# Overflow instances of a mixture-of-experts layer run beside ordinary experts, unit by unit

## The diff under test

An overflow instance no longer has a place of its own in the order. Overflow instances 9, 10 and 11 (as they are now numbered) run beside the ordinary experts 2, 4 and 6: behind each ordinary gate/up unit stands one overflow unit. The down quarters of the overflow instance follow in the next ordinary expert, behind its units 3, 4, 7 and 8. Overflow chunks have a ring of three buffers of their own (guo), overflow down weights a ring of two (wdo), overflow activations a buffer of their own (hTo). The down weights of overflow instances are gathered from the bfloat16 copy, one indirect DMA per quarter in place of four. Room for the buffers comes from hTs, which is stored to DRAM (HSD) once it is complete and fetched back after the last overflow down quarter. Gathers, scatters and loads of the shared down weights change their places in GpSimd's order. The diff, cut to its core:

```diff
-ORDER = [0, 1, 2, 8, 3, 4, 9, 5, 6, 10, 7]
+BESIDE = {2: 9, 4: 10, 6: 11}
+GATHERS = [1, 2, 9, 3, 4, 10, 5, 6, 11, 7, 8]
+DOWNS = [1, 2, 9, 3, 4, 10, 5, 6, 11, 7, 8]
+TURN = {2: (0,), 3: (1,), 4: (2,), 5: (3,), 8: (4, 5), 10: (6, 7)}
+LATE = {3: 0, 4: 1, 7: 2, 8: 3}
...
+    HSD = dtmp("h_shared_kept", [128, NF * TC])
...
-    hTs = [sb(f"hTs{i}", 67584 + 2048 * i, [128, TC], BF16)
-           for i in range(NF)]
+    hTsA = sb("hTs", 67584, [128, NF * TC], BF16)
+    hTs = [hTsA[:, TC * i:TC * (i + 1)] for i in range(NF)]
     hT = [sb(f"hT{i}", 100352 + 1024 * i, [128, CAP], BF16)
           for i in range(NF)]
+    hTo = [sb(f"hTo{i}", 111616 + 1024 * i, [128, CAP], BF16)
+           for i in range(NF)]
+    wdo = [sb(f"wdo{i}", (122880, 67584)[i], [128, NF * 512], BF16)
+           for i in range(2)]
+    guo = [sb(f"guo{i}", (134144, 67584, 75776)[i], [128, 32 * 128], BF16)
+           for i in range(3)]
...
+    v_at, m_at = {}, {}
+    for fc in range(NF):
+        v_at[0, fc] = 2 * fc + 1
+    nv, nm = 2 * NF, 0
+    for pos in range(1, NE + 1):
+        for fc in range(NF):
+            v_at[pos, fc] = nv
+            nv += 1
+            if pos in BESIDE:
+                v_at[BESIDE[pos], fc] = nv
+                nv += 1
+            if pos - 1 in BESIDE and fc in LATE:
+                for a in range(4):
+                    m_at[BESIDE[pos - 1], LATE[fc], a] = nm
+                    nm += 1
+        for q in range(4):
+            for a in range(4):
+                m_at[pos, q, a] = nm
+                nm += 1
...
+    def load_gu_over(e, pos, fc):
+        k = NF * (pos - NE - 1) + fc
+        if k in (1, 2):
+            e.wait_ge(s_hst, 16)
+        if k >= 3:
+            e.wait_ge(s_eu, v_at[NE + 1 + (k - 3) // NF, (k - 3) % NF] + 1)
+        if fc < 3 and pos > NE + 1:
+            e.wait_ge(s_ed, m_at[pos - 1, 3, 3] + 1)
+        c = 2 * k
+        for h in range(2):
+            e.indirect_dma_start(
+                guo[k % 3][:, 2048 * h:2048 * (h + 1)], None, WGU_H,
+                IOA(spidx[:, c + h:c + h + 1], 0),
+                bounds_check=bound["gu"], oob_is_err=False
+            ).then_inc(s_guo[k % 3], 16)
...
+    def load_down_over(e, pos, q):
+        if q >= 2:
+            e.wait_ge(s_ed, m_at[pos, q - 2, 3] + 1)
         else:
-            n = 4 * inst + q
-            e.wait_ge(s_wcx[n % 4], 16 * (n // 4 + 1))
-            e.dma_start(wd[b][:], WDN_B[inst, q]).then_inc(s_wd[b], 16)
+            e.wait_ge(s_eu, v_at[pos, NF - 1] + 1)
+        if q == 0:
+            for i in range(4):
+                e.wait_ge(s_wcx[i], 16 * NE)
+        c = 6 * NF + 4 * (pos - NE - 1) + q
+        e.indirect_dma_start(
+            wdo[q % 2][:], None, WDN_R, IOA(spidx[:, c:c + 1], 0),
+            bounds_check=bound["wd"], oob_is_err=False
+        ).then_inc(s_wdo[q % 2], 16)
...
+        if q < 2:
+            e.wait_ge(s_ed, m_at[NI, 3, 3] + 1)
+        else:
+            e.wait_ge(s_eu, v_at[NI, NF - 1] + 1)
...
-        for pos in range(NP):
-            if pos >= 1:
-                load_down(e, pos, 0)
-                load_down(e, pos, 1)
-            if pos + 1 < NP:
+        e.wait_ge(s_oz, 2)
+        load_gu(e, 1, 0)
+        load_gu(e, 1, 1)
+        gather(e, 1, 2)
+        gather(e, 1, 3)
+        load_gu(e, 1, 2)
+        load_gu(e, 1, 3)
+        for pos in range(1, NE + 1):
+            over = BESIDE.get(pos)
+            late = BESIDE.get(pos - 1)
+            if over:
+                load_gu_over(e, over, 0)
+                load_gu_over(e, over, 1)
+            if late:
+                load_down_over(e, late, 0)
+                load_down_over(e, late, 1)
+            if pos >= 2:
+                for a in range(4):
+                    scatter(e, pos - 1, a)
+            for fc in range(4, NF):
+                load_gu(e, pos, fc)
+                if over:
+                    load_gu_over(e, over, fc - 2)
+                if pos < NE and fc in (4, 5, 8, 10):
+                    gather(e, pos + 1, {4: 0, 5: 1, 8: 2, 10: 3}[fc])
+                if late and fc in (8, 9):
+                    load_down_over(e, late, fc - 6)
+                if pos == 7 and fc == 7:
+                    load_shared_down(e, 2)
+                if pos == 7 and fc == 9:
+                    load_shared_down(e, 3)
+                if pos == 8 and fc in (6, 8):
+                    load_shared_down(e, fc // 2 - 3)
+            load_down(e, pos, 0)
+            load_down(e, pos, 1)
+            if over:
+                load_gu_over(e, over, 9)
+            if pos < NE:
                 load_gu(e, pos + 1, 0)
-            if pos >= 1:
-                load_down(e, pos, 2)
-            if pos + 1 < NP:
+            if over:
+                load_gu_over(e, over, 10)
+            if late:
+                for a in range(4):
+                    scatter(e, late, a)
+            nxt = BESIDE.get(pos + 1)
+            if nxt:
+                gather(e, nxt, 0)
+                gather(e, nxt, 1)
+            load_down(e, pos, 2)
+            if nxt:
+                gather(e, nxt, 2)
+            if pos < NE:
                 load_gu(e, pos + 1, 1)
-            if pos >= 1:
-                load_down(e, pos, 3)
-            else:
-                gather(e, 1, 2)
-                gather(e, 1, 3)
-            for fc in range(2, NF if pos + 1 < NP else 0):
-                load_gu(e, pos + 1, fc)
-                if fc in (2, 3, 7, 9) and pos + 2 < NP:
-                    gather(e, pos + 2, (0, 0, 0, 1, 0, 0, 0, 2, 0, 3)[fc])
-                if fc == 4 and pos >= 1:
-                    for a in range(4):
-                        scatter(e, pos, a)
-                if fc == 10 and spilled(pos + 1):
-                    load_shared_down(e, ORDER[pos] - NE)
-                if fc == 6 and pos + 1 == NP - 1:
-                    load_shared_down(e, 3)
+            load_down(e, pos, 3)
+            if nxt:
+                gather(e, nxt, 3)
+            if pos < NE:
+                load_gu(e, pos + 1, 2)
+                load_gu(e, pos + 1, 3)
         for a in range(4):
-            scatter(e, NP - 1, a)
+            scatter(e, NE, a)
...
-        e.wait_ge(s_eu, v_done(NF * NP - 1))
+        e.wait_ge(s_eh, 2 * NF)
+        e.dma_start(HSD, hTsA[:]).then_inc(s_hst, 16)
+        e.wait_ge(s_ed, m_at[NI, 3, 3] + 1)
+        e.dma_start(hTsA[:], HSD).then_inc(s_hld, 16)
+        e.wait_ge(s_eu, v_at[NE, NF - 1] + 1)
...
+        e.wait_ge(s_rd, R_CNT)
+        for pos in range(1, NE + 1):
+            over = BESIDE.get(pos)
+            late = BESIDE.get(pos - 1)
+            instance_sizes(pos)
+            e.wait_ge(s_gev, 8 * (GATHERS.index(pos) + 1))
+            if over:
+                instance_sizes(over)
+                e.wait_ge(s_gev, 8 * (GATHERS.index(over) + 1))
             for fc in range(NF):
                 k = NF * pos + fc
+                e.wait_ge(s_gu[k % 4], 16 * (k // 4 + 1))
+                gate_up(pos, fc, gu[k % 4])
+                if over:
+                    ko = NF * (over - NE - 1) + fc
+                    e.wait_ge(s_guo[ko % 3], 32 * (ko // 3 + 1))
+                    gate_up(over, fc, guo[ko % 3])
+                if late and fc in LATE:
+                    q = LATE[fc]
+                    e.wait_ge(s_eh, v_at[late, NF - 1] + 1)
+                    e.wait_ge(s_wdo[q % 2],
+                              16 * (2 * (late - NE - 1) + q // 2 + 1))
+                    down(late, q, hTo, wdo[q % 2])
+                if pos < NE:
+                    for h in TURN.get(fc, ()):
+                        gathered_transposed(pos + 1, h)
+            e.wait_ge(s_eh, v_at[pos, NF - 1] + 1)
             for q in range(4):
                 d = 4 * (pos - 1) + q
+                e.wait_ge(s_wd[d % 2], 16 * (d // 2 + 1))
+                down(pos, q, hT, wd[d % 2])
+                if pos + 1 in BESIDE:
+                    gathered_transposed(BESIDE[pos + 1], 2 * q)
+                    gathered_transposed(BESIDE[pos + 1], 2 * q + 1)
+        e.wait_ge(s_hld, 16)
...
+        def down_copied(pos, q):
+            n = DOWNS.index(pos)
+            for a in range(4):
+                m = m_at[pos, q, a]
+                e.wait_ge(s_ed, m + 1)
+                if q == 0 and n >= 1:
+                    e.wait_ge(s_sc[a], 16 * n)
+                e.activation(Dsb[a][:, 512 * q:512 * (q + 1)], pd[m % 3][:],
+                             AF.Copy).then_inc(s_ee, 1)
```

More of the change, by code:

```diff
@@ L298, in build_nc @@
     s_wcx = [sem(f"weights_cast{i}") for i in range(4)]
-    s_wo = [sem("wo_early")] + [sem(f"wo_late{i}") for i in range(8)]
+    s_wo = [sem("wo_early"), sem("wo_late")]
     s_xl = [sem(f"x_residual_ld{i}") for i in range(4)]
@@ L325, in build_nc @@
     s_wd = [sem(f"down_ld{i}") for i in range(2)]
+    s_oz = sem("over_zeroed")
+    s_guo = [sem(f"gate_up_over_ld{i}") for i in range(3)]
+    s_wdo = [sem(f"down_over_ld{i}") for i in range(2)]
+    s_hst = sem("h_shared_stored")
```

(120 more changed lines are left out.)

60 lines of the change are left out of this document (23 added, 37 removed).

## The computation

```python
probs = softmax(x @ gate_w.T)                  # 8 experts
topk_w, topk_ids = top_k(probs, 2)             # 2 per token, weights made to sum to 1
g = einsum('td,edf->etf', x, w_gate)           # D = 2048, F = 1408
u = einsum('td,edf->etf', x, w_up)
h = silu(g) * u
down = einsum('etf,efd->etd', h, w_down)
routed = einsum('te,etd->td', gates, down)
shared = silu(x @ sw_gate) * (x @ sw_up) @ sw_down
y = layernorm(x + routed + shared)
```

## The kernel as it stood

| | |
|---|---|
| median of 3 runs | 2113.35 us (2092.38, 2113.35, 2166.18) |
| time of the profiled execution | 2086.53 us |
| its span on the slowest core (core 0) | 2084.7 us |
| spans of the 8 cores | 2042.0 to 2084.7 us |
| granted TensorE clock, mean of each core | 0.876 to 0.888 |
| busy share of the span: PE, DVE, ACT, POOL | 77%, 33%, 28%, 17% |

### One profiled run, no edit

How to read it: one execution, slowest core, us unless ns; L and a number is a source line. 1 busy time by engine, 2 the same in 40 slices (tenths; PEclk the granted TensorE clock), 3 DMA queues, 4 the chain that set the end, 5 groups by cost and what they waited for, 6 DMA issues and landing times.

```text
span 2084.7 us, 26787 instructions; the slowest of 8 cores (2042.0 to 2084.7 us)
## 1 busy us (share of the span) xinstructions
PE 1599.3 (77%) x11516; PEld 949.4 (46%) x11668; DVE 677.7 (33%) x940; ACT 584.7 (28%) x776; POOL 348.9 (17%) x464
## 2 busy tenths in 40 slices
PE   4989959999985694965678788568784788746885
PEld 1434425555542342422365655445553647445432
DVE  2545636766763444100120201211112102011276
ACT  1213348888880111000012021121122111221211
POOL 2200010000000002100111122541226202451000
PEclk9999979999998897997798899669995899858987
DMA  9799979999999827999499988289864988369652
GB/s 144 137 171 111 107 109 115 113 115 115 117 115 217 150 115 131 95 122 124 88 189 211 213 182 204 73 164 209 185 189 75 185 217 210 105 104 197 270 217 106
DMA packets 73974, 313.65 MB, mean 150 GB/s; under 512 B 36720, under 2 KB 37104, under 8 KB 47792
## 3 DMA queue, kind: packets, MB, share of 16 engines
q0 software_dynamic: 60048, 263.56, 73.9%
q1 hardware_dynamic: 13808, 48.37, 6.7%
HBM read 586.68 MB, written 105.38 MB: 332 GB/s over the span
## 4 chain that ended last, share of the span: by engine, by line
PE 41%; DMA 27%; another core or an unknown queue 8%; ACT 8%; issue 7%; DVE 6%; POOL 3%; POOLq 0%; SPq 0%; DVEq 0%; ACTq 0%
PE pd L948 8%; DMA Ygt<-y1d,idxall 7%; ACT F L1023 6%; PE pQ L737 5%; PE pG L921 4%; PE AOps L810 4%; DMA wd<-wdn_b 4%; PE Sps L781 4%; PE pU L930 3%; PE pc L831 3%; DMA gu<-wgu 2%; DMA xown<-xt 2%; DMA wgu_b<-wgu 2%; DVE yk L1477 2%
## 5 line engine op out<-in xcount | busy, mean ns | idle before, releaser
L1457 DVE TENSOR_TENSOR hT<-gs,pU 128x512 bf16<-128x512 bf16 x121 | 83.2, 688 | 715.8 <-PE pU L930 534.9
L1023 ACT ACTIVATE F<-Sps 128x1024 bf16<-128x1024 f32 x288 | 288.5, 1024 | 56.6 <-PE Sps L788 56.6
L948 PE MATMUL pd<-wd,hT 128*128 128x0 bf16 x1936 | 232.5, 267 | 85.5 <-DMA wd<-wdn,spidx 36.7
L1045 ACT ACTIVATE gs<-pG 128x512 bf16<-128x512 f32 x143 | 85.4, 597 | 739.6 <-PE pG L921 420.5
L921 PE MATMUL pG<-ygT,gu 128*128 128x0 bf16 x1936 | 215.4, 261 | 83.4 <-DMA gu<-wgu 38.0
L930 PE MATMUL pU<-ygT,gu 128*128 128x0 bf16 x1936 | 202.8, 250 | 26.2 <-issue 26.2
L921 PEld LDWEIGHTS pG<-ygT,gu 128*128 128x128 bf16 x1936 | 165.8, 106 | 99.5 <-DMA gu<-wgu 41.7
L948 PEld LDWEIGHTS pd<-wd,hT 128*128 128x128 bf16 x1936 | 118.1, 101 | 201.4 <-DMA wd<-wdn,spidx 37.2
L930 PEld LDWEIGHTS pU<-ygT,gu 128*128 128x128 bf16 x1936 | 164.0, 102 | 50.2 <-issue 28.0
L781 PE MATMUL Sps<-QTA,KTA 70*128 70x512 bf16 (+3 forms) x768 | 174.4, 329 | 14.6 <-DMA QTA<-qx_b 13.3
L810 PE MATMUL AOps<-F,VA 128*128 128x512 bf16 (+3 forms) x728 | 165.8, 327 | 21.9 <-ACT F L1023 9.1
(11 more groups left out here) (190 smaller groups left out, 1609.1 us busy)
## 6 DMA issues: line engine op xcount, KB each, us to landing
gu<-wgu POOLq DMA_DIRECT2D x85, 1024.0 KB
wdn_b<-wdn POOLq DMA_DIRECT2D x32, 1408.0 KB, 49.2
wd<-wdn_b POOLq DMA_DIRECT2D x32, 1408.0 KB
wgu_b<-wgu POOLq DMA_DIRECT2D x14, 1024.0 KB, 46.1
gu<-wgu_b POOLq DMA_DIRECT2D x14, 1024.0 KB
wqT<-wqt POOLq DMA_DIRECT2D x8, 1024.0 KB, 49.2
woT<-wot POOLq DMA_DIRECT2D x16, 512.0 KB, 18.4
ACC<-xo SPq DMA_DIRECT2D x8, 1024.0 KB, 30.5
```

Of the source, the lines that this page charges most:

```text
L948: i = e.matmul(pd[m % 3][:].shape_from_register(shapes[1 + a]), hT[fc][:, 128 * a:128 * (a + 1)], wd[d % 2][:, 512 * fc:512 * (fc + 1)] .s ...
L1023: e.activation(F[G % 4][:], Sps[G % 2][:], AF.Exp).then_inc(s_ae, 1)
```

## Timing with the edit

Run time went down by 4.3%.

The changed kernel takes 2016.19 us (median of 4 runs, 2011.98 to 2020.33) against 2113.01 us: a ratio of 0.9573, 95% interval 0.9501 to 0.9645. Timed a second time on another occasion it gave 0.9635 (0.9564 to 0.9706). It is 4% faster: 76 to 90 us.

What follows compares the result with a forecast made beforehand. In each 241 us period DMA work (180 us) and PE work (176 us) allow no less than 180 us; of 60 us saved, 15 to 25 are charged, leaving about 40, 120 in all: 2113 to 1993 us, range 1930 to 2060.

Steps and rivals of the forecast that it cites:

- at most 60 us a period and 180 us in all can be saved: Overflow instance plus two experts behind it, 241 us: DMA work 180, PE work 176 us, so perfect overlap saves 60.
- About two thirds of that, 120 us: Expected saving over the whole kernel: about 40 us a period, 120 us in all, from 2113 us.
- a charge of 15 to 25 us a period: Deducted from the 60 us for queue waits, scatter waits, shared down loads and storing and fetching shared activations.
- the shared down loads that lose their idle window: Shared down loads no longer have an idle window; part of the 15 to 25 us a period, not sized alone.
- the 6 MB of storing and fetching: Storing and fetching the shared activations adds about 6 MB of traffic; part of the 15 to 25 us a period.
- The empty instances' loads stand behind full chunks in the one queue: GpSimd queue: an overflow unit waits for the ordinary chunk issued ahead; part of the 15 to 25 us a period.
- Copies of one instance wait for the scatter of the one before: Dsb copies wait for the previous instance's scatter, now closer; part of the 15 to 25 us a period.
- The way to the other side: PE waits: 33 units cost 6 us each, down stages 10 us each; nothing saved, about 2150 us; chance slower 0.04.

## Review

### Why the prediction was right in direction and range, and 30 to 44 us too generous

**The main cause.** The weight traffic of the eight experts sets a floor, and the change moved PE's and GpSimd's work for three empty overflow instances under it. With the overflow units put back into one block behind an expert's ordinary units, 52 to 65 of the 76 to 90 us gained were lost again. A second part is separate from this: the down weights of an overflow instance take one indirect DMA per quarter in place of four, which alone made the kernel before 36 us faster (22 to 51). The stretch of all experts on core 0, first gate matmul to last down projection, in the windows view (length, busy PE, PEld, DVE, ACT, POOL, granted clock, DMA share, GB/s). The kernel before:

```profile
1043.00:1962.00 919.00, 672.76 (x6448) 492.82 (x6497) 132.86 (x201) 168.82 (x296) 260.11 (x313) 0.83 0.78 175
```

The changed kernel:

```profile
1038.00:1869.00 831.00, 648.52 (x6448) 475.29 (x6500) 136.10 (x201) 166.78 (x296) 227.35 (x279) 0.90 0.87 199
```

The changed kernel with its overflow units put back into one block behind an expert's ordinary ones:

```profile
1035.00:1916.00 881.00, 660.81 (x6450) 482.73 (x6505) 136.25 (x201) 166.95 (x297) 226.75 (x280) 0.86 0.81 186
```

The kernel before without any overflow instance:

```profile
1033.00:1791.00 758.00, 590.52 (x4674) 418.67 (x4713) 95.47 (x144) 123.08 (x216) 121.57 (x176) 0.91 0.94 212
```

The changed kernel without any:

```profile
1038.00:1805.00 767.00, 590.33 (x4672) 422.57 (x4712) 96.06 (x144) 122.61 (x215) 122.76 (x177) 0.90 0.91 213
```

Length times DMA share is, in this order, 717, 723, 714, 713 and 698 us: the DMA engines do the same work within 4% in all five, and the kernels differ in how long they stand idle beside it (202 us before, 108 us after, 45 us before without overflow). PE's busy time hardly moves either (673 to 649 us).

**The ledger**, in shares of the time before on the chip where the parts were timed (2079 us), and beside it by the same stretch of all experts, as the mean of the eight cores of one profiled execution each:

| step | ratios | us | us by the stretch |
|---|---|---|---|
| three overflow instances in the old order | 1 - 0.921 | 164 | 905 - 750 = 155 |
| one gather per quarter in place of four, alone in the old order | 1 - 0.9825 | -36 | 878 - 905 = -27 |
| alternation, put back into one block | 0.9885 - 0.957 to 0.964 | -52 to -65 | 836 - 881 = -45 |
| overflow left in the changed kernel | 0.957 to 0.964 - 0.929 | 60 to 72 | 836.5 - 763.5 = 73 |
| everything else in the change, no overflow instance present | 0.929 - 0.921 | +15 | 763.5 - 750 = +14 |

164 - 36 - (52 to 65) leaves 63 to 76 us, near the 60 to 72 found by leaving the instances out; by the stretch, 155 - 27 - 45 = 83 us against 73. So the parts add up to within some 10 us, and no closer. The net gain of 77 to 89 us is 164 less 60 to 72 less 15. The rows without overflow rest on one execution each.

**Step by step** (experts are counted by their place in the order, 1 to 8; 2, 4 and 6 have an overflow instance beside them in the changed kernel).

- *Over one overflow instance and the two experts behind it, 241 us, neither the DMA engines nor PE has more than 180 us of work, so at most 60 us a period and 180 us in all can be saved.* The mechanism held, the size was a little too high. The 180 us are reached only with DMA engines that never stand idle. Without the overflow instances experts 2 to 5 of the old order take 92 to 100 us each, at a DMA share of 0.94 to 0.96, so two of them take near 190 us, and taking all three instances away saves 164 us (55 each, 16 us less than 180 in all).
- *About two thirds of that, 120 us, after a charge of 15 to 25 us a period for all that is lost.* Measured 76 to 90 us. What was lost is 75 to 87 us, 25 to 29 us a period: 20 to 24 us for each overflow instance that is left, and 15 us in all for the parts that act without any overflow. Of these parts the prediction named two, the shared down loads that lose their idle window and the 6 MB of storing and fetching. The first made no difference by itself: the kernel before without overflow pays for the same loads in other experts (100, 99 and 96 us for its experts 3, 5 and 7, where the changed kernel without overflow takes 92, 87 and 114). The second is the traffic that only the changed kernel has; that it is the 15 us is argued, not shown.
- *The empty instances' loads stand behind full chunks in the one queue, so an overflow unit waits for the ordinary chunk ahead of it.* They wait: PE stands 20 to 29 us for overflow chunks on each of the eight cores, and on the slowest core two empty chunks land 13 and 15 us after they are issued. What this costs is open. With each overflow chunk issued ahead of the ordinary chunk of its turn the kernel took the same time (2017 to 2033 us against 2015 to 2030), but the waits fell only from 20.9 to 16.2 us.
- *Where the overflow that is left costs its time*, on core 0, with the instances less without: the gate/up projections of experts 2, 4 and 6 take 72, 68 and 68 us against 58, 56 and 59 (35 us in all, and 87, 84 and 83 us with the units in one block); from the first down matmul of experts 1, 3 and 5 to the next expert's first gate matmul it is 41, 38 and 37 us against 34, 34 and 29 (19 us); everything else is 10 us. Of the 19 us only 5 lie within the four quarters. The other 14 stand behind the last quarter: 2 us of transposes, and then an idle stretch of 5.1 to 5.7 us that ends with no other engine's work, against 1.9 to 3.1 us without overflow. PE's program reads the sizes of two instances there in place of one; that this is the cause was not tried.
- *Copies of one instance wait for the scatter of the one before, which now comes closer.* They do, and it was not priced. ScalarE waits for a scatter in one to three places, 5.7 to 26.5 us in all by core, and on no core of the kernel before. PE itself waits for such copies 3.4 us at most. Yet in the chain that ended last one scatter in expert 7 stands with 28.5 us from issue to landing on core 0, and with 27 to 29 us on four other cores.
- *Left out altogether: the one gather per quarter as a gain of its own.* The forecast laid all of the saving on the overlap. Four empty indirect DMAs a quarter held GpSimd at 1.0 us each and 0.3 us between them, with the next expert's chunk behind; with one per quarter the old order took 36 us less. Undoing the alternation costs 52 to 65 us, about half of the 120 us expected of it. That the total still fell inside the range, 1930 to 2060 us, is in part luck: a gain that was not foreseen made up for one that was set too high.
- *The way to the other side: each of the 33 overflow gate/up units costs 6 us beside an expert as it does alone, and nothing is saved.* On core 0 they cost 35 us / 33 = 1.1 us each.

**The clock** follows the order of work. In the overflow stretches it was granted 0.51 to 0.52, the lower of its two levels (1.2 GHz), and in the block of overflow units 0.57; in the experts that now carry overflow units it is 0.89 to 0.96. Behind the first overflow stretch the first 16 gate matmuls of the next expert took 3.92 us, the following groups 2.60 and 2.08 us:

```profile
1384.05 3.92 PE L921 MATMUL pG<-ygT,gu 128*128 128x0 bf16 x16 [2.13 <-issue]
1387.76 2.60 PE L930 MATMUL pU<-ygT,gu 128*128 128x0 bf16 x16
1390.20 2.08 PE L921 MATMUL pG<-ygT,gu 128*128 128x0 bf16 x16
```

The Trainium skill ("TensorE: Matmul & The Clock Gate", Part 1) has the throttled level as the default that activity releases, with which these rows agree. The overflow units themselves are no faster at the higher clock: 16 of their matmuls take 0.54 us in stretches with 0.51 and with 0.89. In the stretch of all experts PE is busy 24 us less than before for the same 6448 matmuls (673 to 649 us), with idle time beside it in both; what the clock is worth in the kernel's time was not measured.

**Open.** In experts 2, 4 and 6 the DMA share is 0.79 to 0.82, which is some 60 us of idle DMA time over the three (0.18 x 108 + 0.21 x 105 + 0.21 x 102); the changed kernel without overflow has 0.94, 0.89 and 0.93 in the same experts, some 22 us. The difference is not explained. Issuing the overflow chunk ahead of the ordinary one brought nothing that could be measured, but it left most of the waits, so a queue of its own for the empty loads remains a rival. How far ahead the rings let the loads run, and the transposes in the down projections, were not tried apart either. Nor was the overlap tried with overflow instances that hold tokens: then their weights would add to the traffic that sets the pace, and the gain of this change need not appear.

### What to carry to other kernels

A phase with little work costs what the whole kernel's bottleneck could have done in it: here multiply length by DMA share, compare the sum over all phases with the floor of the busiest one, and leave the phase out once to get its true price (55 us here, not the 66 us that it lasts). When such a phase is folded into a busy one, look for what it was carrying for others, as the shared down loads here, which then compete with the traffic that sets the pace: expert 7, with two of them and the fetched activations, went from 85 to 116 us. And count the issue time of DMAs that move nothing: a skipped gather costs the DMA engines next to nothing and the engine that issues it over 1 us.

### What the runs showed of the hardware

- An indirect DMA on GpSimd takes 0.97 to 1.06 us with 0.30 us ahead of it even when every index is out of bounds; a direct one takes 0.53 to 0.62 us. The Trainium skill ("DMA: Bandwidth & Descriptors", Latency and other measured facts) gives about 1 us to the first byte of a DMA issued by GpSimd, which it puts down to the writing of the descriptors by software; the indirect ones are near that here, the direct ones shorter.
- Such a DMA is nearly, not wholly, nothing to the DMA engines. GpSimd's queue moved 60048 packets and 263.56 MB in the kernel before, 40176 packets and 263.48 MB without overflow instances, and 54864 packets with one gather per quarter in place of four: 36 DMAs less are 5184 packets less, 144 for each, of about 4 bytes.

```profile
q0 software_dynamic: 60048, 263.56, 73.9%
...
q0 software_dynamic: 54864, 263.53, 75.2%
...
q0 software_dynamic: 40176, 263.48, 80.0%
```

- An empty chunk on a queue with full ones lands late: 13.4 and 15.2 us after its issue on the slowest core of the changed kernel.
- PE did not run matmuls of an empty instance, one behind the other, without gaps. A group of 16 takes 0.54 us at best, but in a row of such units many groups break into pieces, mostly of 1 to 7 matmuls, with 0.2 to 1.2 us of "issue" between them, 9.2 and 7.4 us (up and gate) in the first overflow instance of the kernel before. Placed between ordinary units, in the first 33 us of expert 2 of the changed kernel, the groups ran unbroken. The cause is not known.
